# Two conditioned transformer layers on one core: rows normalised on GpSimd, a prologue around batch 0, the context's normalisation behind the first projection

### What does this kernel compute?

```python
# layer 0
x_norm = modulate(_ln(x), shift_a, scale_a)
qkv = x_norm @ W_qkv + b_qkv
...
attn_w = jax.nn.softmax(jnp.einsum('bqhd,bkhd->bhqk', q, k) * scale, axis=-1)
...
x = x + gate_a[:, None] * attn_out
q_c = _ln(x) @ W_qc + b_qc
kv_c = _ln(context) @ W_kvc + b_kvc
...
x = x + c_attn_out
x_norm2 = modulate(_ln(x), shift_m, scale_m)
h = jax.nn.gelu(x_norm2 @ W_mlp1 + b_mlp1)
x = x + gate_m[:, None] * (h @ W_mlp2 + b_mlp2)
# layer 1: the same three sites with _adaln, _rope on q and k, no gates
```

### Which lines change?

In the list of stages the context's statistics (`cstats`) and its normalisation (`context`) stand around the output projection of layer 0's self-attention, no longer in front of the key product. GpSimd computes `xhat` behind its root, with the same operation on the same tiles. In the prologue the rows of batches 0 and 1 are asked for ahead of the weights of the first product, and the context behind all rows; VectorE does the activation of the conditioning vector and the first statistics ahead of its masks; TensorE multiplies ones with ones eight times at the start and three times behind the first transposes, and turns the biases behind the first modulation products. The context's rows lie in another part of the slot, and the columns of biases come in two groups. `MERGE` and `PLACES` are new throughout; only their names are shown here.

```diff
 QUAD = 4
 PAIR = 2 * HD
 MAXIMA = 5
+IDLE_PRODUCTS = (8, 3)
 MODS = 6 * D // P
 NORMS = {(0, 0): (D, 0), (0, 2): (4 * D, 3 * D), (1, 0): (6 * D, 7 * D), (1, 1): (8 * D, 9 * D), (1, 2): (10 * D, 11 * D)}
 PRE = {(0, 0): 0, (0, 1): 1, (0, 2): 2, (1, 2): 3}
@@ -64,7 +65,8 @@
         out = s[0] + s[1][0:2] + [("maxT", b, l, c, 0)] + s[1][2:4]
         out += p[0][0:2] + [("maxT", b, l, c, 1), ("pv", b, l, c, 0, 0)] + p[0][2:4] + [("pv", b, l, c, 0, 1), ("mix", b, l, c, 0)]
         out += p[1][0:2] + [("pv", b, l, c, 1, 0)] + p[1][2:4] + [("pv", b, l, c, 1, 1), ("mix", b, l, c, 1), ("norm", b, l, c)]
-        return out + ([("bias", b, l, 0)] if (l, 0) in PRE else []) + [("proj", b, l, c), ("add", b, l, 0)]
+        out += ([("cstats", b)] if l == 0 else []) + ([("bias", b, l, 0)] if (l, 0) in PRE else []) + [("proj", b, l, c)]
+        return out + ([("context", b)] if l == 0 else []) + [("add", b, l, 0)]
 
     def cross_attention(l):
         c = CROSS
@@ -77,8 +79,6 @@
     out = [("load", b)]
     for l in range(LAYERS):
         out += ln(l, 0)
-        if l == 0:
-            out += [("context", b)]
         out += self_in(l)
         if (b, l) == (0, 0):
             out += [("gate_rows", b), ("mods", b, 0)]
@@ -90,55 +90,55 @@
     return out + [("store", b)]
 
-MERGE = (
...
+MERGE = (
...
-PLACES = (
...
+PLACES = (
...
@@ -322,8 +322,8 @@
         kc_raw = [k_turn[s][:, :, 0:S] for s in per]
         kc_other = [k_other[s][:, :, 0:S] for s in per]
         q = [sb(f"q{s}", [P, KT, N]) for s in per]
-        ctx_in = [q[s][0:S, 0, :] for s in per]
-        ctx_hat = [q[s][0:S, 1, :] for s in per]
+        ctx_in = [hT[s][0:S, 4, :] for s in per]
+        ctx_hat = [hT[s][0:S, 5, :] for s in per]
         v = [sb(f"v{s}", [P, NT, NH // 2, 2 * PAIR]) for s in per]
         gates = [sb(f"gates{s}", [P, 4, D]) for s in per]
...
@@ -486,7 +486,7 @@
             def load_context(b):
                 s = b % SLOTS
                 if b >= SLOTS:
-                    brought(sp, ("p", b - SLOTS, 1, CROSS, 1, 1))
+                    brought(sp, ("down", b - SLOTS, 1))
                 sp.dma_start(ctx_in[s], ins["ctx"][b]).then_inc(ctx_loaded[s], 16)
 
             def load_context_turned(b):
@@ -509,12 +509,13 @@
 
             load(0)
             sp.dma_start(w_mod[:, :, 0:2 * D], cols(ins["w_mod0"])[:, :, 0:2 * D]).then_inc(first_mods, 16)
-            sp.dma_start(ctx_in[0], ins["ctx"][0]).then_inc(ctx_loaded[0], 16)
+            load(1)
+            load_weights("w_qkv0")
+            load(2)
+            load(3)
+            for b in range(SLOTS):
+                sp.dma_start(ctx_in[b], ins["ctx"][b]).then_inc(ctx_loaded[b], 16)
             load_weights("w_kvc0")
-            load_weights("w_qkv0")
-            for b in range(1, SLOTS):
-                sp.dma_start(ctx_in[b], ins["ctx"][b]).then_inc(ctx_loaded[b], 16)
-                load(b)
             for dst, src in rest_of_mods:
                 sp.dma_start(dst, src).then_inc(rest_mods, 16)
             for dst, src in by_rows:
@@ -545,7 +546,7 @@
                 elif b + SLOTS < B:
                     if st == ("add", b, 0, 2):
                         load_gates(b + SLOTS)
-                    elif st == ("p", b, 1, CROSS, 1, 1):
+                    elif st == ("down", b, 1):
                         load_context(b + SLOTS)
             for i in range(XBUFS):
                 sp.wait_ge(stored[i], len(range(i, B, XBUFS)) * 16)
@@ -564,6 +565,13 @@
                 s = b % SLOTS
                 inv_std(mv[s][:, :, 1], [rstd[s][:, 0, :], rstd[s][:, 1, :]], mv_ready[s], rstd_ready[s],
                         nth(b, 6, site(l, i)), eps_tile[:, l, :], P)
+
+            def ln_xhat(b, l, i):
+                s, xb = b % SLOTS, x[b % XBUFS]
+                pool.wait_ge(rstd_ready[s], nth(b, 6, site(l, i)))
+                for t in range(NT):
+                    last = g.tensor_scalar(xhat[s][:, t, :], xb[:, t, :], mv[s][:, t, 0:1], rstd[s][:, 1, t:t + 1], ALU.subtract, ALU.mult)
+                last.then_inc(xhat_ready[s], 1)
 
             def context(b):
                 s = b % SLOTS
@@ -595,7 +603,9 @@
                 b = st[1]
                 if st[0] == "stats":
                     ln_std(*st[1:])
-                elif st[0] == "context":
+                elif st[0] == "xhat":
+                    ln_xhat(*st[1:])
+                elif st[0] == "cstats":
                     context(b)
                 elif st[0] == "bias":
                     add_bias(*st[1:])
...
@@ -710,14 +720,18 @@
             a.dma_start(ident[:], ins["ident"]).then_inc(ident_load, 16)
             for dst, src in mod_rows_of:
                 a.dma_start(dst, src).then_inc(mod_rows_load, 16)
+            for dst, src in first_cols:
+                a.dma_start(dst, src).then_inc(cols_load, 16)
             act.wait_ge(cond_load, 16)
             a.activation(silu[:, 1], silu[:, 0], ACT.Exp, scale=-1.0).then_inc(pro_exp, 1)
-            for dst, src in by_cols:
-                a.dma_start(dst, src).then_inc(cols_load, 16)
-            act.wait_ge(cols_load, 16 * len(by_cols))
-            act.wait_ge(masks_ready, 2)
+            for dst, src in rest_cols:
+                a.dma_start(dst, src).then_inc(rest_cols_load, 16)
             for st in ORDER:
                 b = st[1]
+                if st == first_k:
+                    act.wait_ge(masks_ready, 2)
+                elif st == first_up:
+                    act.wait_ge(rest_cols_load, 16 * len(rest_cols))
                 if st[0] == "ln":
                     ln(*st[1:])
                 elif st[0] == "k" and st[2] == 0:
@@ -751,19 +765,14 @@
                     last = d.bn_aggr(mv[s][:, t, :], stats[s][:, t, :])
                 last.then_inc(mv_ready[s], 1)
 
-            def ln_xhat(b, l, i):
-                s, e, xb = b % SLOTS, nth(b, 6, site(l, i)), x[b % XBUFS]
-                dve.wait_ge(mv_ready[s], e)
-                dve.wait_ge(rstd_ready[s], e)
-                for t in range(NT):
-                    last = d.tensor_scalar(xhat[s][:, t, :], xb[:, t, :], mv[s][:, t, 0:1], rstd[s][:, 1, t:t + 1], ALU.subtract, ALU.mult)
-                last.then_inc(xhat_ready[s], 1)
+            def context_stats(b):
+                s = b % SLOTS
+                dve.wait_ge(ctx_loaded[s], nth(b, 1) * 16)
+                dve_wrote.wait(dve, dve_wrote.wrote(d.bn_stats(c_stats[s][:], ctx_in[s])))
+                d.bn_aggr(c_mv[s][:], c_stats[s][:]).then_inc(c_mv_ready[s], 1)
 
             def context(b):
                 s, e = b % SLOTS, nth(b, 1)
-                dve.wait_ge(ctx_loaded[s], e * 16)
-                dve_wrote.wait(dve, dve_wrote.wrote(d.bn_stats(c_stats[s][:], ctx_in[s])))
-                d.bn_aggr(c_mv[s][:], c_stats[s][:]).then_inc(c_mv_ready[s], 1)
                 dve.wait_ge(c_mv_ready[s], e)
                 dve.wait_ge(c_rstd_ready[s], e)
                 d.tensor_scalar(ctx_hat[s], ctx_in[s], c_mv[s][:, 0:1], c_rstd[s][:, 1:2], ALU.subtract, ALU.mult).then_inc(ctx_hat_ready[s], 1)
...
@@ -958,6 +967,14 @@
                 last = d.memset(eps_tile[:, l], EPS[l])
             last.then_inc(consts_ready, 1)
 
+            dve.wait_ge(pro_exp, 1)
+            d.tensor_scalar(silu[:, 2], silu[:, 1], 1.0, None, ALU.add).then_inc(pro_dve, 1)
+            dve.wait_ge(pro_dve, 1)
+            d.reciprocal(silu[:, 1], silu[:, 2]).then_inc(pro_dve, 1)
+            dve.wait_ge(pro_dve, 2)
+            d.tensor_tensor(silu[:, 3], silu[:, 0], silu[:, 1], ALU.mult).then_inc(pro_dve, 1)
+            for st in ahead[:-1]:
+                stage(st)
             dve.wait_ge(ident_load, 16)
             by_half = ident[:].rearrange("p (j a n) -> p a j n", a=2, n=HD)
             for h in range(2):
@@ -967,13 +984,7 @@
             for e in range(4):
                 last = d.tensor_reduce(eighth[:, e:e + 1], by_eighth[:, e], AX.XY, ALU.add)
             last.then_inc(masks_ready, 1)
-
-            dve.wait_ge(pro_exp, 1)
-            d.tensor_scalar(silu[:, 2], silu[:, 1], 1.0, None, ALU.add).then_inc(pro_dve, 1)
-            dve.wait_ge(pro_dve, 1)
-            d.reciprocal(silu[:, 1], silu[:, 2]).then_inc(pro_dve, 1)
-            dve.wait_ge(pro_dve, 2)
-            d.tensor_tensor(silu[:, 3], silu[:, 0], silu[:, 1], ALU.mult).then_inc(pro_dve, 1)
+            stage(ahead[-1])
             dve.wait_ge(bias_turned, 1)
             d.tensor_copy(mod_bias[:], psum[:, 6, 0:2 * MODS]).then_inc(bias_read, 1)
             dve.wait_ge(bias_read, 1)
@@ -981,20 +992,20 @@
                 c = slice(scale // P, scale // P + KT)
                 last = d.tensor_scalar(mod_bias[:, c], mod_bias[:, c], 1.0, None, ALU.add)
             last.then_inc(bias_read, 1)
-            for st in ahead:
-                stage(st)
-
-            dve.wait_ge(cols_load, 16 * len(by_cols))
-            dve.wait_ge(masks_ready, 1)
-            for h in range(2):
```

(59 more changed lines are left out.)

### What did one profiled run look like?

How to read it: one execution, slowest core, us unless ns; L and a number is a source line. 1 busy time by engine, 2 the same in 40 slices (tenths; PEclk the granted TensorE clock), 3 DMA queues, 4 the chain that set the end, 5 groups by cost and what they waited for, 6 DMA issues and landing times.

```text
span 835.7 us, 16259 instructions
## 1 busy us (share of the span) xinstructions
PE 806.6 (97%) x6505; PEld 573.1 (69%) x6505; DVE 602.5 (72%) x1167; ACT 447.6 (54%) x759; POOL 209.7 (25%) x249
## 2 busy tenths in 40 slices
PE   2999999999999999899999999999999999999998
PEld 2765677678776666576787656677787655666787
DVE  4596797865857889966824788974766798899610
ACT  1517845863326566557264667667332576567631
POOL 5111313432212312222220212332421231233210
PEclk9999998999999999999999999999999999999999
DMA  9720003000000000001010000000000000000000
GB/s 302 271 103 2 2 5 110 6 26 26 1 26 26 2 1 2 8 2 34 15 37 1 14 2 5 5 10 2 1 0 1 1 2 2 1 2 2 1 26 25
DMA packets 17233, 23.11 MB, mean 28 GB/s; under 512 B 4115, under 2 KB 13312, under 8 KB 17160
## 3 DMA queue, kind: packets, MB, share of 16 engines
q1 hardware_dynamic: 15976, 21.99, 7.9%
q10 hardware_dynamic: 1184, 0.10, 0.1%
HBM read 19.95 MB, written 2.13 MB: 26 GB/s over the span
## 4 chain that ended last, share of the span: by engine, by line
PE 83%; DVE 10%; ACT 2%; issue 2%; POOL 1%; DMA 1%; SPq 0%; ACTq 0%; DVEq 0%; POOLq 0%
PE psum L1018 22%; PE psum L1171 13%; PE psum L1120 11%; PE psum L1150 9%; PE psum L1087 8%; PE psum L1160 6%; PE psum L1027 3%; PE psum L1010 3%; PE psum L1095 3%; PE psum L1106 2%; DVE xhat L759 2%; PE psum L1051 1%; PE psum L1059 1%; ACT probs L689 1%; DVE hT L860 1%
## 5 line engine op out<-in xcount | busy, mean ns | idle before, releaser
L689 ACT ACTIVATE probs<-psum 128x1024 f32<-128x1024 f32 (+1 forms) x192 | 187.7, 1021 | 91.7 <-PE psum L1120 90.5
L856 DVE TENSOR_REDUCE nmax<-psum 128x4 f32<-128x1024 f32 (+1 forms) x192 | 200.3, 1076 | 34.6 <-PE psum L1087 22.7
L1018 PE MATMUL psum<-xT,w_up 128*128 128x256 f32 x512 | 117.8, 382 | 0.3
L1171 PE MATMUL psum<-w_down,hT 128*128 128x256 f32 x512 | 113.6, 380 | 0.0
L1018 PEld LDWEIGHTS psum<-xT,w_up 128*128 128x128 f32 x512 | 95.1, 190 | 21.8 <-issue 5.7
L1171 PEld LDWEIGHTS psum<-w_down,hT 128*128 128x128 f32 x512 | 96.4, 190 | 15.3 <-issue 2.6
L1087 PE MATMUL psum<-hT,q 32*128 32x512 f32 x512 | 100.4, 633 | 1.0 <-DVE nmax L856 0.4
L706 ACT ACTIVATE hT<-psum,b_up 128x256 f32<-128x256 f32 x128 | 53.3, 471 | 75.5 <-PE psum L1018 75.3
L592 POOL TENSOR_TENSOR xhat<-xhat,q 128x512 f32<-128x512 f32 x32 | 41.1, 1285 | 182.6 <-ACT xhat L676 182.6
L632 ACT ACTIVATE xT<-psum,mod_all 128x256 f32<-128x256 f32 x80 | 40.4, 564 | 81.6 <-PE psum L1010 81.3
L592 POOL TENSOR_TENSOR xT<-xT,q 128x512 f32<-128x512 f32 x32 | 42.0, 1314 | 111.1 <-ACT xT L676 111.1
(11 more groups left out here) (113 smaller groups left out, 1192.7 us busy)
## 6 DMA issues: line engine op xcount, KB each, us to landing
gates<-gates_dram SPq DMA_DIRECT2D x8, 512.0 KB, 3.7
x<-in_x SPq DMA_DIRECT2D x8, 256.0 KB, 5.3
w_up<-in_w_up SPq DMA_DIRECT2D x2, 1024.0 KB, 7.5
w_down<-in_w_down SPq DMA_DIRECT2D x2, 1024.0 KB, 10.4
out<-x SPq DMA_DIRECT2D x8, 256.0 KB, 2.2
w_qkv<-in_w_qkv SPq DMA_DIRECT2D x2, 768.0 KB, 9.1
w_kvc<-in_w_kvc SPq DMA_DIRECT2D x2, 512.0 KB, 8.5
probs<-in_w_mod SPq DMA_DIRECT2D x1, 1024.0 KB
```

The source lines that it names most:

```text
L689: reads(a.activation(probs[0:rows, buf, at:at + 2, :], two(full(act, key))[0:rows], ACT.Exp, scale=SCALE), key)
L856: reads(d.tensor_reduce(to, src, AX.X, ALU.max, negate=True), key)
L1018: last = t_.matmul(ps[:, m * N:(m + 1) * N], w[:, kk, at + m * P:at + (m + 1) * P], xT[s][:, kk, :], start=(kk == 0), stop=(kk == KT - 1))
L1171: last = t_.matmul(ps[:, t * D:(t + 1) * D], hT[s][:, f, t * P:(t + 1) * P], w_down[l][:, f, :], start=(f == 0), stop=(f == FT - 1))
```

### How long did it take before?

| | before |
|---|---|
| median of 3 runs | 837.35 us (837.1 to 838.17) |
| profiled execution, its time | 837.47 us |
| profiled execution, its span | 835.7 us |
| chain that ended last | PE 83%, DVE 10%, ACT 2%, issue 2% |
| largest parts of that chain on TensorE | MLP up and the layers' other projections (L1018) 22%, MLP down (L1171) 13%, weights (L1120) 11%, values (L1150) 9%, scores (L1087) 8% |
| granted TensorE clock | 0.9 or more in 39 of 40 slices, 0.8 in one |
| read from and written to device memory | 19.95 MB, 2.13 MB |

### What did the forecast say?

TensorE was taken to bound the kernel, its products covering 806.6 of 835.7 us. A first key product 9 us earlier, less 1.8, 0.7 and about 1.5 us, left 5 us gained: 832.0 us, between 824 and 841 us.

### What happened to the run time?

Slower: a run takes 2.5% more time than it did.

The changed kernel takes 858.7 us (median, 856.66 to 861.39), the kernel before 837.76 us on the same chip: a ratio of 1.0252, 95% interval 1.0239 to 1.0265. It is slower by 21 us. The profiled execution took 858.58 us, its span is 856.7 us.

A forecast was written before the change was run, and what follows sets the result against it.

The forecast's parts named there:

- A row half should cost it about 0.65 us, an estimate from 1285 ns for twice the elements: GpSimd's normalisation in the prologue: about 0.65 us a half, so batch 0's rows are ready near 10 us.
- the right way to the other side: 48 normalisations, each some 0.6 us longer on GpSimd, show on TensorE by 0.25 us each: 12 us, giving 844 us.
- 5 us stay: At the start: first key product 9 us earlier, less 1.8 us transposes, 0.7 us idle products, about 1.5 us gaps.
- The three products of ones behind the first transposes: On TensorE at the start: three idle products, taken to cost 0.7 us of the 9 us lead.
- may move some microseconds either way: Whole span: the order of the stages is all new, worth some microseconds faster or slower.
- taking row work off VectorE gives little by itself: After the start: 45.8 us off VectorE gains little, since TensorE rarely waits for it later.

### Why was the prediction wrong?

It forecast 832.0 us, 5 us faster, and the kernel became 21 us slower, 858.7 us against 837.76 us.

**The main cause** is the length of the row operation on GpSimd. One 128x256 half takes 1240 ns there and took 521 ns on VectorE; a whole normalisation of two halves 2.43 us. TensorE, which has to transpose these rows, waited 22.5 us for them over 21 times, and between 20 and 800 us it stood idle for 25.9 us in place of 11.0 us. With only a quarter of each row normalised (the rest of the tile set to zero once, at the start), the changed kernel took 836.2 us with 10.9 us idle; with the mean subtracted and the product left out, 841.4 us. The move alone, put into the kernel before, cost 35 us (872.6 us).

**The step that failed first: "A row half should cost it about 0.65 us, an estimate from 1285 ns for twice the elements."** The estimate took the time to go by elements, from an operation with two tile inputs, to one with two column scalars and two arithmetic steps. It measured 1240 ns. The prediction named the right way to the other side, rows longer on GpSimd and shown on TensorE, and gave it 844 us, outside its range, with 0.17 for any slower time; it had the added length at 0.6 us for a normalisation, and the rows were in fact ready 1.8 us later behind the variance (4.71 against 2.92 us, means of the 48). With that, TensorE began 32 of the 48 groups of transposes less than 0.2 us after their rows were ready; it had been 5.

The Trainium skill, "GPSIMD Engine Reference", section 4.1 (Engine selection), calls GpSimd's operations with one input roughly line-rate, and those with two some 2 times slower than VectorE. This case does not agree: the operation with one tile input took 1240 ns against 521 ns on the mean, 2.4 times as long. The measurement decides.

**The step on the start, "5 us stay", failed too.** It let batch 0 through alone, with its first key product 9 us earlier, near 13 us, of which 5 us were to remain. The product did come earlier, at 15.61 us instead of 22.30 us. But most of that lead is lost behind it, as the timeline of the changed kernel shows:

```profile
8.93 2.43 POOL L573 TENSOR_SCALAR xhat<-x,mv,rstd 128x256 f32<-128x256 f32 x2
...
11.42 0.66 PE L1021 MATMUL psum<-ident,xhat 128*128 128x128 f32 x4 [2.23 <-POOL xhat L573]
...
11.91 2.73 PE L1218 MATMUL psum<-v 128*128 128x256 f32 x6
...
12.44 2.43 POOL L573 TENSOR_SCALAR xhat<-x,mv,rstd 128x256 f32<-128x256 f32 x2
...
14.92 0.84 PE L1021 MATMUL psum<-ident,xhat 128*128 128x128 f32 x4 [0.29 <-POOL xhat L573]
...
15.61 1.89 PE L1029 MATMUL psum<-xT,w_qkv 128*128 128x256 f32 x8
...
16.74 2.43 POOL L573 TENSOR_SCALAR xhat<-x,mv,rstd 128x256 f32<-128x256 f32 x2
...
19.23 0.66 PE L1021 MATMUL psum<-ident,xhat 128*128 128x128 f32 x4 [1.73 <-POOL xhat L573]
19.72 3.62 PE L1029 MATMUL psum<-xT,w_qkv 128*128 128x256 f32 x16
```

GpSimd brings one batch after the other through its long rows, which end at 11.36, 14.87 and 19.17 us, and each of the three groups of transposes waits for it. The three products of ones behind the first transposes, put at 0.7 us, took 2.73 us, with the granted clock at a mean of 0.91 over the first 20 us. By 20 us TensorE had been busy with work for 5.68 us in place of 5.21 us. The modulation products took 1.85 of that in place of 3.58 us, so what follows them was 2.2 us ahead, not 5 us.

The row length explains most of this, but not the rest of the forecast. With quarter rows on GpSimd, at 593 ns a half near the 0.65 us assumed, the first key product began at 14.40 us, the three products of ones took 1.46 us, and by 20 us TensorE had been busy with work for 7.81 us, so what follows the modulation products (1.85 us there too) was 4.3 us ahead. Yet that kernel as a whole took 836.2 us against 837.2 us: even at about the assumed price of a half some 1 us was won, at the edge of the noise, and not 5 us. Where the rest of the lead went is not shown.

**The remark that the new order "may move some microseconds either way" was too mild.** With GpSimd's rows it is worth a lot: order, prologue and context together made the kernel with whole rows on GpSimd 13.9 us faster (872.6 to 858.7 us), and 5.6 us faster with quarter rows. With the rows back on VectorE the same order took 884.9 us, 47.5 us more than the kernel before, and VectorE started on the rows 1.88 us behind the root of the variance there, in place of 0.79 us (means of the 48). How the gain divides between order, prologue and the later context was not tried.

**What the runs do not speak against:** that taking row work off VectorE gives little by itself. VectorE's busy time fell from 602.5 to 570.8 us, and with quarter rows on GpSimd (593 ns a half, near VectorE's 521 ns) the time came out at 836.2 us, at the edge of no change (0.9983 times before, 0.9966 to 1.0); the kernel before with such rows and nothing else of the change took 841.8 us. No run took the work off VectorE without adding it to GpSimd.

**Not foreseen at all** was the clock. Behind one wait for rows of 2.68 us the granted clock stood at 1.2 GHz, the lower of its two levels, and over the span 12.0 us of full clock were missing after the change against 3.3 us before. The Trainium skill, "TensorE: Matmul & The Clock Gate", Part 1, says that idleness takes the array's clock to half and activity releases it; the trace agrees behind this wait, with a mean of 0.51 from 346.4 to 353.3 us. Idleness is not the only thing in front of such stretches: in the kernel before, the clock had a mean of 0.65 from 123.7 to 130.5 us with TensorE busy all along, behind modulation products. By such stretches, some 7 of the 8.7 us that the change added come behind waits for rows, the rest behind modulation products from 43.9 us on; the same products before, from 51.6 us on, were followed by no such stretch. How much time the clock by itself costs was not tried.

### What carries over to other kernels?

Before a step moves to another engine, price it there by an operation of its own form (how many inputs, scalars and arithmetic steps), not by elements of another form; here that was a factor of two, and it made a kernel at the edge of no change (836.2 us with a half at 593 ns) into one that is 21 us slower. On a chain that a nearly full TensorE waits for, the time from input to output of the step counts and not the busy share of the engine that gives it away: VectorE lost 32 us of work here, and the time rose. An order of stages that is fitted to one placement is part of that placement, so an undo of the placement alone (884.9 us here) says little about either; shortening the suspected operation in place (836.2 and 841.4 us here) says it directly.

### What did the runs show of the hardware?

On GpSimd a tensor_scalar with two column scalars and two steps took 1240 ns for 128x256 and 593 ns for 128x64, so by estimate about 3.4 ns per element of a row beside a fixed part of some 380 ns (a line through the two); without the second step 128x256 took 935 ns, so that step costs about 1.2 ns per element of a row. A product of two tiles of 128x512 took 1283 ns, about as long as the two-step operation on half the elements.

TensorE's granted clock fell to 1.2 GHz behind waits of 2.68 and 2.38 us, and also with no wait at all: in the kernel before, 48 instructions of modulation products ran from 120.5 us on, and the clock had a mean of 0.65 from 123.7 to 130.5 us, with TensorE busy throughout. Sixteen such products took 3.58 us behind an idle TensorE and 1.85 us behind products of ones with ones.
